# Embedding matmuls in tiles of 64 by 64, and both weight transfers on ScalarE's queue

### Which function is being tuned?

```python
def layer(x, adj, W_u, diag_u, par_u, W_i, diag_i, par_i, ln_gamma, ln_beta):   # x 5120 x 64, adj 5120 x 5120, float32
    x_u, x_i = x[:2048], x[2048:]
    u = par_u[0] * par_u[1] * (diag_u[:, None] * x_u @ W_u) + x_u
    i = par_i[0] * par_i[1] * (diag_i[:, None] * x_i @ W_i) + x_i
    e = jnp.concatenate([u, i])
    h = adj @ (adj.T @ e)
    return layernorm(h) * ln_gamma + ln_beta + x

result = layernorm(x + layer(x, adj, ...))
```

### What was edited?

A batch of `embed` took four matmuls of 128 rows by 128 columns, with 128 moving columns of the block-diagonal weights, of which half are zero. Now each of the four becomes four matmuls with 64 rows, 64 output partitions and 64 moving columns: `z` chooses the panel of the pair (rows 0 to 63 or 64 to 127 of the transposed x) and `c` the half of the panel's 128 nodes. Even panels (z = 0) go to one PSUM bank and odd panels to the next, banks 2 and 3 for even batches, 5 and 6 for odd ones. VectorE's scaling reads the two banks in one instruction. The second weight transfer, which SyncE issued between the first two x transfers, is issued by ScalarE between the first weight transfer and the vectors.

```diff
-        xw_ps = [bank[2], bank[3]]
+        xw_ps = [psum[:, 512 * b:512 * (b + 2)].rearrange("p (z c) -> p z c", z=2) for b in (2, 5)]
...
+        def by_pair(ap):
+            return ap.rearrange("p (i z d) -> p i z d", z=2, d=D)
+
+        def on_pairs(ap):
+            n = ap.shape[1]
+            return ap.rearrange("p (i z d) -> p i z d", z=2, d=1).to_broadcast([P, n // 2, 2, D])
...
             load_x(0)
-            load_w(sp, 1)
             load_x(1)
...
             act.dma_start(const_sb, constants).then_inc(const_in, 16)
             load_w(act, 0)
+            load_w(act, 1)
             act.dma_start(vec_row, vectors).then_inc(vec_in, 16)
...
-                nc.vector.tensor_tensor(by_panel(e_tmp[k % 2]), by_panel(xw_ps[k % 2][:, :]),
-                                        on_rows(row_scale[:, k * BATCH:(k + 1) * BATCH]), ALU.mult).then_inc(e_scaled, 1)
+                xw = xw_ps[k % 2][:, :, 0:BATCH // 2 * D].rearrange("p z (i d) -> p i z d", d=D)
+                nc.vector.tensor_tensor(by_pair(e_tmp[k % 2]), xw, on_pairs(row_scale[:, k * BATCH:(k + 1) * BATCH]),
+                                        ALU.mult).then_inc(e_scaled, 1)
...
                 for j in range(BATCH // 2):
-                    at = slice(j * P, (j + 1) * P)
-                    mm = pe.matmul(xw_ps[k % 2][:, at], xt_sb[k % 2][:, at], w2[:, g * P:(g + 1) * P], start=True, stop=True)
+                    for z in range(2):
+                        of = slice(D * z, D * (z + 1))
+                        for c in range(2):
+                            at = j * P + D * c
+                            mm = pe.matmul(xw_ps[k % 2][D * c:D * (c + 1), z, j * D:(j + 1) * D], xt_sb[k % 2][of, at:at + D],
+                                           w2[of, g * P + D * z:g * P + D * (z + 1)], start=True, stop=True)
```

### What did one profiled run look like?

One profiled execution on the slowest core, in us unless ns is written; L12 is line 12 of the kernel. 1 busy time (PEld: TensorE's weight loads), 2 busy tenths in 40 slices (PEclk: granted clock), 3 DMA queues, 4 the chain that ended last, 5 costly groups with the idle time before them and its releaser, 6 DMA issues.

```text
span 388.8 us, 15416 instructions
## 1 busy us (share of the span) xinstructions
PE 376.8 (97%) x7126; PEld 251.6 (65%) x7126; DVE 269.6 (69%) x276; ACT 104.1 (27%) x255; POOL 88.8 (23%) x100
## 2 busy tenths in 40 slices
PE   8989999999999999999999999999999999999991
PEld 7868766556666666666666666666666666566781
DVE  5997544665648494948557593948576584999976
ACT  2122210401250270143016102601520170025342
POOL 2300030303059311304030402213040304030432
PEclk9999999999999999999999999999999999999996
DMA  7999999999994989898898989898998999600004
GB/s 231 330 361 365 386 386 384 387 384 386 384 386 142 328 250 339 261 329 309 286 313 260 335 274 336 253 339 278 304 312 271 328 277 345 185 4 3 3 3 137
DMA packets 62582, 108.66 MB, mean 280 GB/s; under 512 B 3499, under 2 KB 16428, under 8 KB 62518
## 3 DMA queue, kind: packets, MB, share of 16 engines
q1 hardware_dynamic: 62208, 107.52, 81.8%
q10 hardware_dynamic: 310, 0.15, 0.2%
HBM read 106.35 MB, written 1.31 MB: 277 GB/s over the span
## 4 chain that ended last, share of the span: by engine, by line
PE 86%; SPq 7%; DMA 3%; DVE 2%; issue 0%; ACT 0%
PE psum L836 44%; PE psum L790 41%; SPq L354 6%; DMA ring<-in_adj_dram 3%; PE psum L854 1%; SPq L314 1%; PE psum L864 0%; DVE turned L691 0%; DVE x_all L697 0%; DVE x_all L710 0%; DVE h_sums L729 0%; SPq L301 0%; DVE y_rep L701 0%; ACT turned L509 0%; DVE y_rep L666 0%
## 5 line engine op out<-in xcount | busy, mean ns | idle before, releaser
L625 DVE STREAM_TRANSPOSE turned<-ring 128x1280 f32<-128x1280 f32 (+1 forms) x138 | 198.4, 1498 | 64.8 <-PE psum L836 64.1
L790 PE MATMUL psum<-ring,e_all 128*64 128x256 f32 (+2 forms) x1760 | 179.0, 361 | 1.0 <-DMA ring<-in_adj_dram 1.0
L790 PEld LDWEIGHTS psum<-ring,e_all 128*64 128x64 f32 x1760 | 118.9, 137 | 62.0 <-issue 11.4
L836 PE MATMUL psum<-turned,y_rep 32*64 32x320 f32 (+1 forms) x4416 | 157.9, 433 | 1.0 <-ACT y_rep L457 1.0
L836 PEld LDWEIGHTS psum<-turned,y_rep 32*64 32x64 f32 x4416 | 96.5, 132 | 57.7 <-issue 8.3
L402 POOL TENSOR_TENSOR h_sums<-h_new,h_sums 128x320 f32<-128x320 f32 (+1 forms) x72 | 61.4, 884 | 272.0 <-ACT h_new L470 272.0
L457 ACT COPY y_rep<-y_own 32x256 f32<-32x256 f32 (+2 forms) x152 | 59.5, 391 | 90.6 <-DVE y_own L635 88.8
L470 ACT COPY h_new<-psum 128x320 f32<-128x320 f32 (+1 forms) x72 | 29.3, 433 | 159.2 <-PE psum L836 139.9
L635 DVE STREAM_TRANSPOSE y_own<-psum 128x256 f32<-128x256 f32 (+2 forms) x11 | 4.6, 422 | 42.0 <-PE psum L790 42.0
L625 DVE STREAM_TRANSPOSE ring<-ring 128x1024 f32<-128x1024 f32 (+1 forms) x22 | 28.3, 1352 | 0.1
L836 PE MATMUL psum<-ring,y_rep 32*64 32x256 f32 (+1 forms) x704 | 22.5, 404 | 0.0
(11 more groups left out here) (57 smaller groups left out, 76.2 us busy)
## 6 DMA issues: line engine op xcount, KB each, us to landing
ring<-in_adj_dram SPq DMA_DIRECT2D x160, 512.0 KB, 5.4
ring<-in_adj_dram SPq DMA_DIRECT2D x10, 1024.0 KB, 14.2
ring<-in_adj_dram SPq DMA_DIRECT2D x10, 640.0 KB, 10.3
ring<-in_adj_dram SPq DMA_DIRECT2D x10, 384.0 KB, 7.2
x_all<-in_x_dram SPq DMA_DIRECT2D x5, 256.0 KB, 4.5
out_dram<-x_all SPq DMA_DIRECT2D x2, 384.0 KB, 3.3
out_dram<-x_all SPq DMA_DIRECT2D x2, 256.0 KB, 2.3
ring<-in_constants_dram ACTq DMA_DIRECT2D x1, 96.0 KB, 3.2
```

Of the source, the lines that this page charges most:

```text
L625: nc.vector.transpose(slot(b, k).rearrange("p (m t i) -> p t m i", i=Q, m=GA), of.rearrange("p t (m j) -> p t m j", j=Q)).then_inc(t_ready, 1)
L790: mm = pe.matmul(y_ps(b)[D * c:D * (c + 1), 0:cols], e_all[:, t * D:(t + 1) * D], panels(b)[:, t, cols * c:cols * (c + 1)], start=(t == 0) ...
L836: mm = pe.matmul(h_ps(b, chunk)[g][D * h:D * (h + 1), 0:cols], y_rep[b % 2][rows, m * D:(m + 1) * D], by_half[rows, i, h], start=(m == 0 a ...
```

### How fast was the old version?

| what | us |
|---|---|
| median of 3 runs | 391.28 |
| the profiled execution | 390.56 |
| its span in the profile | 388.8 |
| TensorE matmul busy | 376.8 (97%) |
| VectorE busy | 269.6 (69%) |
| ScalarE busy | 104.1 (27%) |
| GpSimd busy | 88.8 (23%) |
| TensorE waiting for adjacency transfers | 1.0 |

### What was expected?

The opening was taken as bound by the transfers, TensorE about 1.0 us behind. TensorE's 41.86 us plus +0.4 us gave 42.26 us, a gain of 0.6 us at 42.86: 390.7 us, between 389.5 and 391.8 us.

### Faster or slower?

Slower: a run takes 1.0% more time than it did.

The changed kernel takes 395.12 us (median of 5 runs, 394.56 to 395.71). The kernel before, run beside it, takes 391.06 us (5 runs, 390.09 to 391.46). The ratio is 1.0105, with a 95% interval of 1.0085 to 1.0125: 4.1 us slower. The forecast was 390.7 us, between 389.5 and 391.8 us.

What follows compares the result with a forecast made beforehand.

Steps and rivals of the forecast that it cites:

- Step 1: Opening up to 42.86 us: bound by the transfers, TensorE about 1.0 us behind; later transfers asked for about 0.77 us earlier.
- Step 2: Start of the embedding: vectors and diagonals, issued 0.7 us later and ahead in TensorE's order, may cost 0 to 0.7 us.
- Step 3: Embedding batches: 0.028 to 0.034 us an instruction whatever its size, 0.9 to 1.1 us a batch, -0.4 to +0.6 us over five.
- the sum: TensorE's side at 42.86 us: late vectors and diagonals plus smaller embedding matmuls, likeliest +0.4 us on 41.86 us.
- strongest way to slower: Late vectors and diagonals (0.7 us) and dearer small matmuls (0.6 us, and 0.3 us) put the time at 391.9 us.

### Why was the prediction wrong?

**The outcome and its cause.** The change costs 4.1 us, in two halves of 2.1 us each, and both arise in the first 35 us. With the tiles alone (the second weight transfer back on SyncE) the kernel took 392.88 us and with the queue move alone (the embedding matmuls as before) 392.83 us, beside 390.76 us for the kernel before. The tiles cost time because TensorE runs out of instruction code: it stands still for 1.95 us at 17.94 us. The queue move costs time because the vectors and diagonals, which stand ahead of the embedding in TensorE's order, land late: the first embedding matmul starts at 10.09 instead of 7.57 us. In the changed kernel the delay is 2.52 us there, 1.24 us at the y matmuls of load 2 of the first band (17.06 against 15.82 us), as the cheaper batches win time back, about 3.3 us at load 3 behind the standstill (19.89 us), and 4.09 us at VectorE's transposes (23.91 against 19.82 us), behind a stretch at half clock (granted clock 0.50, 1.2 GHz). The first product starts 4.09 us late too (29.56 against 25.47 us).

**Step 1, "the opening is bound by the transfers, with TensorE about 1.0 us behind".** Wrong. The forecast took it that SyncE's stream, once 0.77 us earlier, would bring the end forward. It was read from the chain of waits and from the two waits for adjacency (0.65 us at 23.21 us and 0.35 us at 42.86 us). (The matmul at 42.86 us, which the forecast calls a product, is one of y, line 790.) But the first product starts when VectorE has done three transposes, turned y and ScalarE has copied it, and VectorE starts them when the last embedding batch is added. That is a chain behind the embedding, not behind the transfers, and TensorE's wait of 0.95 us for ScalarE ahead of the first product was its mark. The forecast left that wait out; the 0.65 us ahead of it were no slack. Rows of the kernel before:

```profile
19.82 4.29 DVE L625 STREAM_TRANSPOSE turned<-ring 128x1280 f32<-128x1280 f32 x3
24.03 0.24 DVE L635 STREAM_TRANSPOSE y_own<-psum 128x96 f32<-128x96 f32 x1
...
25.47 3.54 PE L836 MATMUL psum<-turned,y_rep 32*64 32x320 f32 x96 [0.95 <-ACT y_rep L457]
```

VectorE's timeline with the queue move alone shows the same chain, moved as a whole:

```profile
21.19 0.69 DVE L578 TENSOR_TENSOR ring<-psum,row_scale 128x512 f32<-128x512 f32 x1 [0.27 <-PE psum L776]
21.92 0.69 DVE L583 TENSOR_TENSOR e_all<-ring,e_all 128x512 f32<-128x512 f32 x1
22.53 4.29 DVE L625 STREAM_TRANSPOSE turned<-ring 128x1280 f32<-128x1280 f32 x3
26.74 0.24 DVE L635 STREAM_TRANSPOSE y_own<-psum 128x96 f32<-128x96 f32 x1
```

Each of these stands 2.71 us later than before, and so does the first product (28.18 us). Only 0.4 us was given back at the wait of 42.86 us (the product behind it starts at 47.04 instead of 44.74 us), and the span of this execution is 1.7 us longer (390.5 and 388.8 us). So the lead that SyncE's stream gained was worth little: the waits for adjacency went, and TensorE came later.

**Step 2, that the late vectors and diagonals "may cost 0 to 0.7 us".** Mis-sized: they cost 2.5 us. The diagonals were issued 0.67 us later (3.42 instead of 2.75 us) and held TensorE until 5.0 us after their issue, while before they had been there at 6.17 us, at most 3.4 us after it. By the records of their packets the last one ends at 4.67 us in the kernel before and at 7.68 us in the changed one. The first embedding matmul started 2.52 us later. In the kernel before, the last small transfer was issued at 2.75 us, 0.11 us ahead of the first adjacency load. In the changed one the first adjacency load goes out at 1.73 us and the second at 3.08 us, between and ahead of them. So moving a transfer off SyncE sped up the very traffic that the small ones then had to share the DMA engines with. Ahead of them in ScalarE's queue there are now also two weight transfers and not one: their packets run from 3.75 to 5.78 us, beside 3.17 to 3.80 us for one in the kernel before. How much of the delay is this and how much the adjacency traffic, no run parts.

With the queue move alone and the diagonals put first, the 0.5 KB of vectors became the late ones (waited for until 7.40 us), so it is the place in the order and not the transfer.

A slower stretch adds to it: with the queue move alone the first 16 embedding matmul records took 3.62 us, not 3.21. The four transposes of a batch take 1.1 us at first and 0.6 us later, and the change from one to the other came later with the late start (before 10.6 us in the kernel before, at about 13.2 us there). This is the pace of half clock: with the tiles alone a batch of transposes at 9.59 us takes 1.11 us, where the granted clock reads 0.50, and 0.66 us where it reads 1.00. The 1.00 that the profile prints for the first 10 us of the kernel before is no measurement: the trace's records of the clock begin at 10.22 us in it, and at 13.47 us with the queue move alone.

**Step 3, "an instruction has a price of about 0.028 to 0.034 us whatever its size".** Wrong, in the kernel's favour. The matmuls priced had 128-row weights; in 64 by 64 tiles 32 records take 0.63 us at full clock, 0.020 us each (0.030 us in the first two batches, at the slow pace just told). A batch gains 0.35 us at full clock and the first two together 1.1 us (1.92 us from the first to the next transpose, 3.05 before). By this step alone the change would have gained.

**What the sum did not hold: instruction code.** The forecast took TensorE's instructions as always at hand; it had no term for them, and this is what made the tiles a loss. In the kernel before, the 449th instruction is executed at 21.15 us, and the first code packet is complete at 17.61 us, 3.5 us ahead. In the changed kernel a batch has 64 instructions and not 16, so the 449th is executed at 17.7 us, 192 instructions further in the same work, and the packet is complete at 18.47 us; TensorE goes on 1.4 us behind it. The stop is 1.95 us, and after it the granted clock was at half for 3.4 us, so that 16 matmuls took 1.55 us and not 0.88. With the tiles alone there are stops of 1.98, 1.94 and 0.62 us after 449, 705 and 961 instructions, and each packet adds 256. When 20 instructions were put in ahead of the changed kernel's embedding, the second stop moved ten matmul records forward; the first was gone, and the kernel took 392.75 us in its one run. With two matmuls per pair of panels, where the kernel before has one and the changed one four (32 instructions a batch, both weight transfers on ScalarE's queue), there was no stop. With the tiles alone and the adjacency stream paused around 12 us, the code landed 3.5 us sooner and the first stop was gone. Every wait of TensorE's matmuls that the profile puts down to "issue", which is to no releaser, in the traces of all eight kernels, stands at the 450th instruction or a multiple of 256 behind it. Three of them come late: 1.05 us at 53.27 us (the 1,730th) with the pause, 0.88 us at 304.45 us (the 11,202nd) with the 20 instructions, and 0.36 us at 212.27 us (the 7,362nd) with the matmuls as before and the diagonals put first.

The other transfers put the code off: from the moment at which TensorE passes its 450th, 706th, 962nd or 1218th instruction the next packet starts 3.1 to 4.3 us later at a DMA share of 1.00 to 1.09 (28 cases up to 40 us), but within 1.1 us of such a place (every 256 instructions further on) between 352 and 378 us, at a share of about 0.015 (47 cases). The packet takes about 1.1 us in both.

The Trainium skill states in Runtime: NRT & Kernel Launch, section Instruction fetch mechanics, that instructions are refilled in blocks of 16 KiB, 256 instructions, over a DMA queue of their own. The traces agree, with 57 packets of 16 KB and stops 256 instructions apart. The Trainium skill also calls, in the same section, the cost of crossing a block "mostly hidden". In the kernel before that holds; in the changed one TensorE loses 1.95 us at its 450th instruction, and the measurement decides.

What of the forecast held: the weights themselves were not what delayed the first embedding matmul (centred at 7.61 us, needed at 10.09 us), and the adjacency loads did land earlier (the first at 6.77 instead of 7.25 us). The forecast's strongest way to slower named the late vectors and diagonals, but stopped at 391.9 us, as it used the delay of the issue as the delay of the landing and had nothing for instruction code.

**Open.** What sets the moment at which the first code packet comes. Unlike the later ones it has no steady distance to a place in TensorE's program. It began within 0.2 us of the 257th instruction in the kernel before, with the queue move alone, with the pause and with the 20 extra instructions, 0.7 us ahead of it with the diagonals first, but 1.6 us after it with two matmuls per pair and 3.2 to 3.3 us after it in the changed kernel and with the tiles alone. The DMA share was about 1.1 in all of these but the one with the pause, so the share alone doesn't explain it, and the two runs that removed the first stop by an earlier packet, with the pause and with the 20 instructions, were taken once each. Open too is why half clock follows the standstill of 1.95 us and not the one of 1.98 us. The halves' costs of 2.1 us add up to the whole partly by chance, since the later stops of the tiles alone (1.94 and 0.62 us) shrink to 0.24 us in the changed kernel, where TensorE runs slower between them.

### What carries over to other kernels?

Count instructions as well as time. Where the DMA engines are full, a packet landed 4.3 to 5.3 us after TensorE had passed into a block of 256 instructions, and a TensorE that had run dry went on 1.3 to 1.6 us behind it. So here a stage that spends 256 instructions in less than about 6 to 7 us can run dry (the stops with the tiles alone end 6.7 us apart), and stops can fall in a stage that was not touched. The mark of it is "issue" ahead of TensorE (a wait for which the profile names no releaser) at points a multiple of 256 instructions apart. Small transfers that the first stage needs are best asked for ahead of the bulk, though no run here tests that as a cure, and a change that lets the bulk start earlier has to be checked against every small transfer issued after it. And slack is read from the wait that ends last ahead of a joint (here ScalarE's copy of y), not from the waits for data ahead of it.

### What did the runs show of the hardware?

- 64 by 64 tiles of float32 with 64 moving columns, even and odd panels in banks of their own: 0.017 to 0.020 us for a matmul record at a granted clock of 1.00 and 0.030 to 0.033 us at 0.50, beside 0.12 us at 1.00 for one of 128 by 128 with 128 columns.
- A transfer of 0.5 KB held TensorE until 4 us after its issue, and one of 20 KB until 5.0 us after it, at a DMA share of 0.96 to 1.10.
- A packet of instruction code takes about 1.1 us, whether the DMA engines are full or almost idle; full engines put off its start, by 3.1 to 4.3 us against at most 1.1 us. TensorE resumes 1.3 to 1.6 us behind its end.
- A standstill of 1.95 us was followed by a granted clock of 0.50 in the changed kernel; nearly the same standstill (1.98 us) with the tiles alone was not.
- Ahead of the trace's first record of the clock (10.22 us in the kernel before) the profile prints 1.00, while four transposes take 1.1 us there and 0.6 us later: the pace, and not the printed clock, tells the level.
- Twenty instructions of no use, in a stretch where TensorE only waits, made the changed kernel 2.4 us faster in one run.
